# Six whole-unit buffers of x in place of five in thirds, with each load issued behind the store of a full unit

## The chip, the cores and the metric

The kernel runs on one core of one Trainium2 chip. The time is device microseconds of one execution, the median of several runs; the kernel runs its whole input in one launch. Besides these times there is one profiled execution, from which all rows below are taken.

## The reference

The input x has 32 images of 112 x 112 pixels and 96 channels, float32. With _gn a group normalization over 32 groups of 3 channels (mean and variance over all pixels of an image and the 3 channels of a group), the reference is

```python
y = _gn(x)
conv = depthwise_conv_5x5(y, kernel)          # padding SAME, one 5x5 filter per channel
gate = conv * alpha[0, 0] + bias[0, 0]
out = x + (gate * y + y)                      # = x + (alpha*conv + bias + 1) * y
```

## The kernel before, in words

The work is cut into 64 units (UNITS). A unit is one of the 32 groups of channels with 16 of the 32 images. The host lays x out so that a unit is one tile of 128 partitions: a partition holds a row and column position within a strip of the image (with halo rows, so some pixels are there twice), and along the free dimension stand 12 jobs (4 strips x 3 channels), 16 images and 28 patches, float32. That is 12 x 16 x 28 x 4 = 21,504 bytes per partition and 2.7525 MB per unit and direction. Two jobs make a pair; a unit has 6 pairs. In SBUF, x has five slots (X_SLOTS), g (the normalized x) two, t (the gated product) four, taps and weights two each.

What each engine does for unit u:

- SyncE (line 118 on) issues all DMAs, on one queue, in program order. A unit moves in three chunks of four jobs (CHUNKS = 3), each 0.9175 MB in 128 rows of 7,168 bytes. load(u, c) (line 120) fetches a chunk into slot u % 5, and first waits on x_stored of that slot and chunk, that is, until the chunk of the unit five back has been stored. store(u, c) (line 128) waits until the adds of that chunk's pairs are done (pair_added) and writes the chunk out. Each chunk has its own two semaphores. load_taps (line 136) fetches 0.258 MB of filter taps every second unit. The head of the program issues the loads of units 0 to 4 without waiting. Then the loop of line 154 interleaves, in step u: store(u-1, 1), load(u+4, 0), store(u-1, 2), load(u+4, 1), in odd steps the taps, store(u, 0), load(u+4, 2).
- VectorE computes per image the statistics of x (bn_stats, line 229, 16 per unit) and the short chains that make mean and reciprocal root of them (lines 237 to 278), and per pair the gate t = (conv + bias + 1) * g (line 285). Its order is written out by hand (line 325 on): in step u stand the six gates of unit u, between them the sixteen statistics of unit u+3 and the chains of unit u+2. The first statistics of unit u+3 come right behind the first gate of unit u, and wait there for all three chunks of the load (line 227).
- ScalarE scales taps into weights (line 187), takes roots (line 193) and writes g = x * rstd + shift (line 200), one unit ahead of the gates.
- TensorE convolves (line 387), pair by pair, into three PSUM pair buffers, and averages the statistics over partitions (line 354).
- GpSimd adds t to x in place (line 478), which completes a pair of the output; a chunk can be stored when its two pairs are added. It also writes half of g of unit 0.

A gate waits until its buffer of t is free: `if pair >= T_SLOTS: dve.wait_ge(pair_added, pair - T_SLOTS + 1)` (line 284), the add four pairs back.

Of the kernel before, what the change touches and what calls it, by code (L numbers as in the profile page):

```python
# [8 lines left out]
GROUPS = 32  # L9
# [3 lines left out]
P = 128  # L13
# [14 lines left out]
UNITS = GROUPS * UNITS_PER_GROUP  # L28
JOBS = STRIPS * GROUP_CH
JOB = UNIT_IMAGES * PATCHES  # L30
PAIRS = JOBS // 2
CHUNKS = 3
CHUNK_JOBS = JOBS // CHUNKS
CHUNK_PAIRS = CHUNK_JOBS // 2
RUN = 512 // UNIT_IMAGES

X_SLOTS = 5
G_SLOTS = 2
W_SLOTS = 2
T_SLOTS = 4  # L40
FIRST_IMAGES = 8
PSUM_PAIRS = 3
OWN, LEFT, RIGHT = range(3)
# [8 lines left out]
def build(nc, x_in, taps_in, masks_in, alpha_in, bias_in, matrices_in, out):  # L52
# [5 lines left out]
    with ExitStack() as ctx:  # L58
        def sb(name, shape):
            return ctx.enter_context(nc.sbuf_tensor(name, shape, fp32))  # L60

        def sem(name):
            return ctx.enter_context(nc.semaphore(name))

        x = sb("x", [P, X_SLOTS, JOBS, UNIT_IMAGES, PATCHES])
        g = sb("g", [P, G_SLOTS, JOBS, UNIT_IMAGES, PADDED])
        t = sb("t", [P, T_SLOTS, 2 * UNIT_IMAGES, PATCHES])
        taps = sb("taps", [P, W_SLOTS, GROUP_CH, SETS, MAIN])
# [22 lines left out]
        offset_ps = scratch[:, 0, 0:2 * UNIT_IMAGES].rearrange("p (b e) -> p b e", e=2)  # L91
        newton_a, newton_b = scratch[:, 1, 0:UNIT_IMAGES], scratch[:, 2, 0:UNIT_IMAGES]

        x_loaded = [[sem(f"x_loaded{s}_{c}") for c in range(CHUNKS)] for s in range(X_SLOTS)]
        x_stored = [[sem(f"x_stored{s}_{c}") for c in range(CHUNKS)] for s in range(X_SLOTS)]
        taps_loaded = [sem(f"taps_loaded{s}") for s in range(W_SLOTS)]
        constants_loaded = sem("constants_loaded")
        cleared = sem("cleared")
# [15 lines left out]
        pair_added = sem("pair_added")  # L114
# [2 lines left out]

        @block.sync
        def _(sp):
            def load(u, c):  # L120
                slot, visit = u % X_SLOTS, u // X_SLOTS
                if visit:
                    sp.wait_ge(x_stored[slot][c], visit * 16)
                jobs = slice(c * CHUNK_JOBS, (c + 1) * CHUNK_JOBS)
                sp.dma_start(x[:, slot, jobs].rearrange("p n b j -> p (n b j)"),
                             x_in[u, :, c, :]).then_inc(x_loaded[slot][c], 16)

            def store(u, c):
                slot = u % X_SLOTS
                sp.wait_ge(pair_added, u * PAIRS + (c + 1) * CHUNK_PAIRS)  # L130
                jobs = slice(c * CHUNK_JOBS, (c + 1) * CHUNK_JOBS)
                sp.dma_start(out[u, :, c, :],
                             x[:, slot, jobs].rearrange("p n b j -> p (n b j)")
                             ).then_inc(x_stored[slot][c], 16)

            def load_taps(group):
                if group >= W_SLOTS:
                    sp.wait_ge(weights_ready, group - W_SLOTS + 1)
                sp.dma_start(taps[:, group % W_SLOTS].rearrange("p c e m -> p (c e m)"),
                             taps_in[group]).then_inc(taps_loaded[group % W_SLOTS], 16)  # L140

            for c in range(CHUNKS):
                load(0, c)
            sp.dma_start(matrices[:], matrices_in).then_inc(constants_loaded, 16)
            sp.dma_start(masks[:], masks_in).then_inc(constants_loaded, 16)
            sp.dma_start(alpha[:], alpha_in.to_broadcast([P, 1])).then_inc(constants_loaded, 16)
            sp.dma_start(bias[:], bias_in.to_broadcast([P, 1])).then_inc(constants_loaded, 16)
            load_taps(0)
            for u in range(1, X_SLOTS):
                for c in range(CHUNKS):  # L150
                    load(u, c)
                if u == 1:
                    load_taps(1)
            for u in range(UNITS):
                ahead = u + X_SLOTS - 1
                more = u >= 1 and ahead < UNITS
                if u >= 1:
                    store(u - 1, 1)
                if more:
                    load(ahead, 0)  # L160
                if u >= 1:
                    store(u - 1, 2)
                if more:
                    load(ahead, 1)
                if u % 2 == 1 and u // 2 + 2 < GROUPS:
                    load_taps(u // 2 + 2)
                store(u, 0)
                if more:
                    load(ahead, 2)
            store(UNITS - 1, 1)  # L170
            store(UNITS - 1, 2)
            for slot in range(X_SLOTS):
                visits = (UNITS - slot + X_SLOTS - 1) // X_SLOTS
                for c in range(CHUNKS):
                    sp.wait_ge(x_stored[slot][c], visits * 16)

        @block.scalar
        def _(act):
# [41 lines left out]
        def _(dve):  # L220
            STEPS = 6

            def statistics(u, images):
                slot = u % X_SLOTS
                for b in images:
                    if b == 0:
                        for c in range(CHUNKS):
                            dve.wait_ge(x_loaded[slot][c], (u // X_SLOTS + 1) * 16)
                    last = nc.vector.bn_stats(moments[:, u % 2, b].rearrange("p e n -> p (e n)"),  # L229
                                              x[:, slot, :, b, :])  # L230
                    if b == UNIT_IMAGES - 1:
                        last.then_inc(moments_ready, 1)
# [47 lines left out]
            def gate(u, p):  # L280
                pair = u * PAIRS + p
                dve.wait_ge(pair_convolved, pair + 1)
                if pair >= T_SLOTS:
                    dve.wait_ge(pair_added, pair - T_SLOTS + 1)
                nc.vector.scalar_tensor_tensor(  # L285
                    t[:, pair % T_SLOTS],
                    conv[pair % PSUM_PAIRS][:, :, :, 0:PATCHES].rearrange("p n b j -> p (n b) j"),
# [18 lines left out]
            def second_chain(u):  # L306
# [4 lines left out]
                find_shift(u)  # L311

            statistics(0, range(UNIT_IMAGES))
            statistics(1, range(0, 3))
            first_chain(0)
            statistics(1, range(3, 7))
            second_chain(0)
            statistics(1, range(7, UNIT_IMAGES))
# [147 lines left out]
        def _(pool):  # L466
# [5 lines left out]
            for u in range(UNITS):  # L472
                for p in range(PAIRS):
                    pair = u * PAIRS + p
                    pool.wait_ge(pair_gated, pair + 1)
                    xp = x[:, u % X_SLOTS, 2 * p:2 * p + 2].rearrange("p n b j -> p (n b j)")
                    tp = t[:, pair % T_SLOTS].rearrange("p b j -> p (b j)")
                    nc.gpsimd.tensor_tensor(xp, xp, tp, ALU.add).then_inc(pair_added, 1)  # L478


def _lanes():

    halo = [(r, w, False) for r in (-2, -1) for w in range(COLS)]
    halo += [(ROWS + r, w, False) for r in range(HALO) for w in range(COLS)]
    main = [(r, w, True) for w in range(COLS) for r in range(ROWS)]
    return [halo + main, main + halo]


def _columns(job):

    result = []
    for half in range(2):
        if job % 2 == 0:
            pairs = [2 * j + half for j in range(PATCHES)]
        elif half == 0:
            pairs = [4 * i + 1 for i in range(BLOCK)] + [4 * i for i in range(BLOCK)]
        else:
            pairs = [4 * i + 3 for i in range(BLOCK)] + [4 * i + 2 for i in range(BLOCK)]
        result.append(pairs)
    return result  # L500


def _lay_out_x(x):

    import numpy as np
    padded = np.zeros((IMAGES, HEIGHT + 2 * HALO, WIDTH, CHANNELS), x.dtype)
    padded[:, HALO:HALO + HEIGHT] = x
    result = np.empty((GROUPS, UNITS_PER_GROUP, P, JOBS, UNIT_IMAGES, PATCHES), x.dtype)
    for job in range(JOBS):
        strip, c = divmod(job, GROUP_CH)  # L510
        for half, (lanes, pairs) in enumerate(zip(_lanes(), _columns(job))):
            for k, (row, col, _) in enumerate(lanes):
                at = [COLS * h + col for h in pairs]
                a = padded[:, HALO + strip * ROWS + row][:, at, c::GROUP_CH]
                a = a.reshape(UNITS_PER_GROUP, UNIT_IMAGES, PATCHES, GROUPS)
                result[:, :, half * HALF + k, job] = a.transpose(3, 0, 1, 2)
    return result.reshape(UNITS, P, CHUNKS, CHUNK_JOBS * JOB)


def _lay_out_taps(kernel):  # L520
# [78 lines left out]
```

## Time and profile before

| | us |
|---|---|
| median of 3 runs | 1003.38 |
| lowest and highest | 993.36, 1007.71 |
| the profiled execution | 998.62 |
| its span | 996.8 |

The span is the time between the first and the last instruction of the profile; the rest, 1.8 us, lies around it. PE is TensorE's matmuls, DVE VectorE, ACT ScalarE, POOL GpSimd, SPq the DMA issues of SyncE. Lines (L285) are those of the kernel. The TensorE clock was granted at 0.997 of full speed over the span.

### The profile page before, as it was taken

Reading aid. Unit: us, or ns where it says so; the run is one execution under the profiler, and the core shown is the slowest. Engines: PE = TensorE matmul, PEld = TensorE weight load, DVE = VectorE, ACT = ScalarE, POOL = GpSimd, SP = SyncE. Lnnn points to the kernel's source line nnn. Section 1 sums busy time; section 2 is a strip of 40 time slices with the busy share of each in tenths; the row PEclk is TensorE's granted clock in tenths of the full one; section 3 lists DMA queues with packets and bytes.
Section 4 is the critical chain, followed back from the end, with each engine's and each line's share of the span. In section 5 each row is a group of like instructions: output and inputs, shape, how many; then the busy total and the mean of one; then the engine's idle time right before and its main releaser. Section 6 shows DMA issues by size and latency. Waiting matters only on the chain.

```text
span 996.8 us, 32329 instructions
## 1 busy us (share of the span) xinstructions
PE 942.9 (95%) x13824; PEld 619.5 (62%) x13824; DVE 931.1 (93%) x1989; ACT 655.3 (66%) x1178; POOL 808.8 (81%) x396
## 2 busy tenths in 40 slices
PE   0899999999999999999999999999999999999996
PEld 0566655666656666665665665666666666666675
DVE  6899999999999999999999999999999999999963
ACT  2566775766776766775765776766776766676670
POOL 0488887888888888887888887888888888888887
PEclk9999999999999999999999999999999999999998
DMA  8699999999999999999999999999999999999754
GB/s 352 262 362 384 376 369 368 383 387 387 382 368 381 380 381 385 384 371 367 369 371 383 375 389 376 376 382 387 381 382 388 391 376 372 384 379 378 284 204 199
DMA packets 60623, 362.73 MB, mean 364 GB/s; under 512 B 7104, under 2 KB 11328, under 8 KB 60480
## 3 DMA queue, kind: packets, MB, share of 16 engines
q1 hardware_dynamic: 60480, 360.67, 94.4%
q8 instruction: 108, 1.77, 0.7%
q14 instruction: 35, 0.29, 0.1%
HBM read 184.49 MB, written 176.16 MB: 362 GB/s over the span
## 4 chain that ended last, share of the span: by engine, by line
DVE 54%; DMA 27%; issue 8%; PE 5%; POOL 5%; SPq 0%; POOLq 0%; DVEq 0%
DVE moments L229 25%; DVE t L285 23%; DMA x<-x_in 16%; DMA out<-x 11%; POOL x L478 5%; PE conv L387 5%; DVE moments L248 1%; DVE scratch L262 1%; DVE scratch L267 1%; DVE rstd L272 1%; DVE rstd_raw L258 1%; DVE scratch L240 1%; DVE offset L240 0%; PE averages L354 0%; DVE square_sum L253 0%
## 5 line engine op out<-in xcount | busy, mean ns | idle before, releaser
L387 PE MATMUL conv<-g,weights 64*64 64x448 f32 (+1 forms) x12288 | 937.9, 450 | 13.2 <-DVE t L285 9.1
L478 POOL TENSOR_TENSOR x<-x,t 128x896 f32<-128x896 f32 x384 | 803.6, 2100 | 160.2 <-DVE t L285 159.5
L387 PEld LDWEIGHTS conv<-g,weights 64*64 64x64 f32 x12288 | 587.0, 133 | 308.7 <-issue 183.6
L200 ACT ACTIVATE g<-x,shift,rstd 128x336 f32<-128x336 f32 x1016 | 577.1, 662 | 221.5 <-DVE t L285 218.6
L229 DVE BATCH_NORM_STATS2 moments<-x 128x6 f32<-128x336 f32 x1024 | 453.5, 496 | 16.5 <-DMA x<-x_in 16.3
L285 DVE SCALAR_TENSOR_TENSOR t<-conv,bias_plus_one,g 128x896 f32<-128x896 f32 x384 | 436.7, 1137 | 21.2 <-PE conv L387 20.8
L354 PEld LDWEIGHTS averages<-moments,matrices 64*64 64x64 f32 x1024 | 50.0, 136 | 36.1 <-issue 18.8
L193 ACT ACTIVATE std<-averages,eps 128x16 f32<-128x16 f32 x64 | 17.5, 273 | 82.7 <-PE averages L354 82.7
L354 PE MATMUL averages<-moments,matrices 64*64 64x16 f32 x1024 | 46.2, 204 | 24.5 <-DVE moments L229 24.3
L187 ACT ACTIVATE weights<-taps,tap_scale 128x504 f32<-128x504 f32 x96 | 61.4, 704 | 0.0
L354 PEld LDWEIGHTS averages<-square_sum,matrices 64*64 64x64 f32 x512 | 32.3, 134 | 24.4 <-DVE square_sum L253 18.6
L354 PE MATMUL averages<-square_sum,matrices 64*64 64x16 f32 x512 | 34.5, 200 | 8.7 <-DVE square_sum L253 8.3
L469 POOL TENSOR_SCALAR g<-x,rstd,shift 128x336 f32<-128x336 f32 x8 | 4.9, 632 | 23.4 <-DVE shift L277 23.4
L253 DVE TENSOR_REDUCE square_sum<-moments 128x16 f32<-128x64 f32 x64 | 14.1, 220 | 2.2
L248 DVE SCALAR_TENSOR_TENSOR moments<-scratch,offset 128x32 f32<-128x32 f32 x64 | 13.1, 204 | 2.2
L258 DVE RECIPROCAL rstd_raw<-std 128x16 f32<-128x16 f32 x64 | 15.0, 235 | 0.0
L267 DVE SCALAR_TENSOR_TENSOR scratch<-scratch,rstd_raw 128x16 f32<-128x16 f32 x64 | 11.7, 182 | 2.2
L262 DVE SCALAR_TENSOR_TENSOR scratch<-averages,rstd_raw 128x16 f32<-128x16 f32 x64 | 11.7, 182 | 2.2
L272 DVE SCALAR_TENSOR_TENSOR rstd<-scratch,rstd_raw 128x16 f32<-128x16 f32 x64 | 11.1, 174 | 2.2
L277 DVE SCALAR_TENSOR_TENSOR shift<-averages,rstd 128x16 f32<-128x16 f32 x64 | 11.1, 174 | 2.2
L240 DVE TENSOR_TENSOR scratch<-moments,averages 128x32 f32<-128x32 f32 x64 | 12.5, 195 | 0.2 <-PE averages L354 0.2
L240 DVE TENSOR_TENSOR offset<-moments,averages 128x32 f32<-128x32 f32 x64 | 12.0, 187 | 0.0
(11 smaller groups left out, 7.2 us busy)
## 6 DMA issues: line engine op xcount, KB each, us to landing
x<-x_in SPq DMA_DIRECT2D x192, 896.0 KB, 7.7
out<-x SPq DMA_DIRECT2D x192, 896.0 KB, 7.1
taps<-taps_in SPq DMA_DIRECT2D x32, 252.0 KB, 8.0
matrices<-matrices_in SPq DMA_DIRECT2D x1, 64.0 KB, 7.6
masks<-masks_in SPq DMA_DIRECT2D x1, 1.5 KB, 7.1
alpha<-alpha_in SPq DMA_DIRECT2D x1, 0.5 KB, 7.7
bias<-bias_in SPq DMA_DIRECT2D x1, 0.5 KB, 7.8
```

The lines of the kernel that those rows point to most:

```text
L187: last = nc.scalar.activation(blocks[:, :, :, 0:MAIN], taps[:, slot], ACT.Copy, scale=tap_scale[:, variant:variant + 1])
L200: last = nc.scalar.activation(g[:, u % G_SLOTS, :, b, 1:1 + PATCHES], x[:, u % X_SLOTS, :, b, :], ACT.Identity, scale=rstd[:, u % 2, b:b + ...
L229: last = nc.vector.bn_stats(moments[:, u % 2, b].rearrange("p e n -> p (e n)"), x[:, slot, :, b, :])
L240: last = nc.vector.tensor_tensor(into, moments[:, u % 2, :, :, 1], mean_ps.unsqueeze(2).to_broadcast([P, UNIT_IMAGES, 2]), ALU.subtract)
L248: nc.vector.scalar_tensor_tensor(moments[:, u % 2, :, :, 0], offset_ps, float(BN_COUNT), offset[:], ALU.mult, ALU.mult).then_inc(dve_step, 1)
L258: nc.vector.reciprocal(rstd_raw[:], std[:]).then_inc(dve_step, 1)
L262: nc.vector.scalar_tensor_tensor(newton_a, var_ps, EPS, rstd_raw[:], ALU.add, ALU.mult).then_inc(dve_step, 1)
L267: nc.vector.scalar_tensor_tensor(newton_b, newton_a, -0.5, rstd_raw[:], ALU.mult, ALU.mult).then_inc(dve_step, 1)
L285: nc.vector.scalar_tensor_tensor(t[:, pair % T_SLOTS], conv[pair % PSUM_PAIRS][:, :, :, 0:PATCHES].rearrange("p n b j -> p (n b) j"), bias ...
L354: return nc.tensor.matmul(columns[into * HALF:(into + 1) * HALF], matrices[inputs, matrix, :], values[inputs], start=start, stop=stop)
L387: return nc.tensor.matmul(conv[pair % PSUM_PAIRS][into * HALF:(into + 1) * HALF, j, :, first:last], weights[inputs, u // UNITS_PER_GROUP % ...
L478: nc.gpsimd.tensor_tensor(xp, xp, tp, ALU.add).then_inc(pair_added, 1)
```

## The change

x gets six slots and t three. A unit is loaded by one transfer and stored by one, each of 2.7525 MB in 128 rows of 21,504 bytes; only the last unit is still stored in three parts. In step u of the loop SyncE waits until all six pairs of unit u are added, issues the store of unit u and right behind it the load of unit u+5. That goes into the slot of unit u-1, whose store was issued one step earlier, and waits on that store. The taps follow behind the load. The head issues the loads of units 0 to 5. The statistics wait for one semaphore instead of three. The arrays in DRAM have the same content in the same order under a shape of one chunk fewer dimensions.

```diff
-CHUNKS = 3
-CHUNK_JOBS = JOBS // CHUNKS
-CHUNK_PAIRS = CHUNK_JOBS // 2
+LAST_STORES = 3
-X_SLOTS = 5
+X_SLOTS = 6
-T_SLOTS = 4
+T_SLOTS = 3
...
-            def load(u, c):
+            def load(u):
                 slot, visit = u % X_SLOTS, u // X_SLOTS
                 if visit:
-                    sp.wait_ge(x_stored[slot][c], visit * 16)
-                jobs = slice(c * CHUNK_JOBS, (c + 1) * CHUNK_JOBS)
-                sp.dma_start(x[:, slot, jobs].rearrange("p n b j -> p (n b j)"),
-                             x_in[u, :, c, :]).then_inc(x_loaded[slot][c], 16)
-
-            def store(u, c):
-                slot = u % X_SLOTS
-                sp.wait_ge(pair_added, u * PAIRS + (c + 1) * CHUNK_PAIRS)
-                jobs = slice(c * CHUNK_JOBS, (c + 1) * CHUNK_JOBS)
-                sp.dma_start(out[u, :, c, :],
-                             x[:, slot, jobs].rearrange("p n b j -> p (n b j)")
-                             ).then_inc(x_stored[slot][c], 16)
+                    sp.wait_ge(x_stored[slot], visit * 16)
+                sp.dma_start(x[:, slot].rearrange("p n b j -> p (n b j)"),
+                             x_in[u]).then_inc(x_loaded[slot], 16)
+
+            def store(u):
+                sp.wait_ge(pair_added, (u + 1) * PAIRS)
+                sp.dma_start(out[u], x[:, u % X_SLOTS].rearrange("p n b j -> p (n b j)")
+                             ).then_inc(x_stored[u % X_SLOTS], 16)
+
+            def store_part(u, c):
+                sp.wait_ge(pair_added, u * PAIRS + (c + 1) * PAIRS // LAST_STORES)
...
-            for u in range(UNITS):
+            for u in range(UNITS - 1):
                 ahead = u + X_SLOTS - 1
-                more = u >= 1 and ahead < UNITS
-                if u >= 1:
-                    store(u - 1, 1)
-                if more:
-                    load(ahead, 0)
-                if u >= 1:
-                    store(u - 1, 2)
-                if more:
-                    load(ahead, 1)
-                if u % 2 == 1 and u // 2 + 2 < GROUPS:
+                store(u)
+                if u >= 1 and ahead < UNITS:
+                    load(ahead)
+                if u % 2 == 0 and u // 2 + 2 < GROUPS:
                     load_taps(u // 2 + 2)
-                store(u, 0)
-                if more:
-                    load(ahead, 2)
-            store(UNITS - 1, 1)
-            store(UNITS - 1, 2)
+            for c in range(LAST_STORES):
+                store_part(UNITS - 1, c)
...
-                        for c in range(CHUNKS):
-                            dve.wait_ge(x_loaded[slot][c], (u // X_SLOTS + 1) * 16)
+                        dve.wait_ge(x_loaded[slot], (u // X_SLOTS + 1) * 16)
```

## Rows read from the trace of the kernel before

**Rows 1.** The page's head: span, and busy time and share of each engine.
```profile
span 996.8 us, 32329 instructions
...
PE 942.9 (95%) x13824; PEld 619.5 (62%) x13824; DVE 931.1 (93%) x1989; ACT 655.3 (66%) x1178; POOL 808.8 (81%) x396
```

**Rows 2.** The page's groups by line: operation, count, busy us, mean ns, idle before.
```profile
L478 POOL TENSOR_TENSOR x<-x,t 128x896 f32<-128x896 f32 x384 | 803.6, 2100 | 160.2 <-DVE t L285 159.5
...
L229 DVE BATCH_NORM_STATS2 moments<-x 128x6 f32<-128x336 f32 x1024 | 453.5, 496 | 16.5 <-DMA x<-x_in 16.3
L285 DVE SCALAR_TENSOR_TENSOR t<-conv,bias_plus_one,g 128x896 f32<-128x896 f32 x384 | 436.7, 1137 | 21.2 <-PE conv L387 20.8
```

**Rows 3.** The chain that ended last: shares by engine, then pieces (start us, us, what).
```profile
DVE 54%; DMA 27%; issue 8%; PE 5%; POOL 5%; SPq 0%; POOLq 0%; DVEq 0%
...
111.61 2.12 POOL x L478
...
113.74 5.59 DMA out<-x
...
119.34 9.84 DMA x<-x_in
...
129.31 0.11 DVE moments L229
```

**Rows 4.** The list of waits: us in total, times, longest us; then SyncE's queue.
```profile
DVE moments L229 <- DMA x<-x_in: 16.3, 21, 1.4
...
DVE t L285 <- POOL x L478: 0.3, 1, 0.3
...
SPq L132 <- POOL x L478: 494.8, 192, 27.2
SPq L125 <- DMA out<-x: 318.8, 174, 4.1
```

**Rows 5.** The timeline: start us, us, what, idle time before it and its releaser.
```profile
500.22 1.15 DVE L285 SCALAR_TENSOR_TENSOR t<-conv,bias_plus_one,g 128x896 f32<-128x896 f32 x1
...
503.58 0.34 SPq L132 DMA_DIRECT2D out<-x  x1
...
509.40 0.33 SPq L125 DMA_DIRECT2D x<-x_in  x1
...
514.85 1.15 DVE L285 SCALAR_TENSOR_TENSOR t<-conv,bias_plus_one,g 128x896 f32<-128x896 f32 x1
...
516.08 4.16 POOL L478 TENSOR_TENSOR x<-x,t 128x896 f32<-128x896 f32 x2 [1.22 <-DVE t L285]
...
516.75 1.13 DVE L285 SCALAR_TENSOR_TENSOR t<-conv,bias_plus_one,g 128x896 f32<-128x896 f32 x1
...
518.22 0.34 SPq L132 DMA_DIRECT2D out<-x  x1
...
519.22 1.33 DVE L229 BATCH_NORM_STATS2 moments<-x 128x6 f32<-128x336 f32 x3 [1.34 <-DMA x<-x_in]
...
970.94 1.15 DVE L285 SCALAR_TENSOR_TENSOR t<-conv,bias_plus_one,g 128x896 f32<-128x896 f32 x1 [1.15 <-PE conv L387]
```

**Rows 6.** Stretches: us, busy (count) of PE, PEld, DVE, ACT, POOL, clock, DMA share, GB/s.
```profile
20.00:36.00 16.00, 8.44 (x62) 5.02 (x64) 15.37 (x48) 8.84 (x17) 4.91 (x8) 1.00 1.01 419
200.00:300.00 100.00, 97.88 (x1456) 64.17 (x1452) 97.12 (x211) 69.80 (x126) 84.60 (x41) 1.00 0.99 381
...
960.00:980.00 20.00, 20.00 (x287) 16.62 (x283) 10.56 (x14) 9.08 (x16) 18.05 (x10) 1.00 0.47 193
```

**Rows 7.** DMA, 992 to 996.8 us in 40 slices; then all stores: issues and landing.
```profile
GB/s 0 0 0 0 0 0 0 0 0 0 0 0 836 119 597 358 418 538 239 657 60 777 179 478 478 299 597 60 717 239 0 0 0 0 0 0 0 0 0 0
...
L132 SPq DMA_DIRECT2D out<-x x192: 332/344/348, 44.5 to 992.6; - x192
...
DMA to landing us min/median/max: 3.5/7.1/9.3
```

**Rows 8.** The page's DMA queues: packets, MB, share of 16 engines.
```profile
q8 instruction: 108, 1.77, 0.7%
```

More of the change, by code:

```diff
@@ L92, in build @@
         newton_a, newton_b = scratch[:, 1, 0:UNIT_IMAGES], scratch[:, 2, 0:UNIT_IMAGES]
-        x_loaded = [[sem(f"x_loaded{s}_{c}") for c in range(CHUNKS)] for s in range(X_SLOTS)]
-        x_stored = [[sem(f"x_stored{s}_{c}") for c in range(CHUNKS)] for s in range(X_SLOTS)]
+        x_loaded = [sem(f"x_loaded{s}") for s in range(X_SLOTS)]
+        x_stored = [sem(f"x_stored{s}") for s in range(X_SLOTS)]
+        ends_stored = [sem(f"ends_stored{c}") for c in range(LAST_STORES)]
         taps_loaded = [sem(f"taps_loaded{s}") for s in range(W_SLOTS)]
@@ L119, in _ @@
         def _(sp):
-            def load(u, c):
+            def load(u):
                 slot, visit = u % X_SLOTS, u // X_SLOTS
                 if visit:
-                    sp.wait_ge(x_stored[slot][c], visit * 16)
-                jobs = slice(c * CHUNK_JOBS, (c + 1) * CHUNK_JOBS)
-                sp.dma_start(x[:, slot, jobs].rearrange("p n b j -> p (n b j)"),
-                             x_in[u, :, c, :]).then_inc(x_loaded[slot][c], 16)
-            def store(u, c):
-                slot = u % X_SLOTS
-                sp.wait_ge(pair_added, u * PAIRS + (c + 1) * CHUNK_PAIRS)
-                jobs = slice(c * CHUNK_JOBS, (c + 1) * CHUNK_JOBS)
-                sp.dma_start(out[u, :, c, :],
-                             x[:, slot, jobs].rearrange("p n b j -> p (n b j)")
-                             ).then_inc(x_stored[slot][c], 16)
+                    sp.wait_ge(x_stored[slot], visit * 16)
[7 more added lines that the diff above has]
+                sp.wait_ge(pair_added, u * PAIRS + (c + 1) * PAIRS // LAST_STORES)
+                size = JOBS // LAST_STORES
+                sp.dma_start(out[u, :, c * size * JOB:(c + 1) * size * JOB],
+                             x[:, u % X_SLOTS, c * size:(c + 1) * size].rearrange("p n b j -> p (n b j)")
+                             ).then_inc(ends_stored[c], 16)
             def load_taps(group):
@@ L140, in load_taps @@
                              taps_in[group]).then_inc(taps_loaded[group % W_SLOTS], 16)
-            for c in range(CHUNKS):
-                load(0, c)
+            load(0)
             sp.dma_start(matrices[:], matrices_in).then_inc(constants_loaded, 16)
@@ L149, in _ @@
             for u in range(1, X_SLOTS):
-                for c in range(CHUNKS):
-                    load(u, c)
+                load(u)
                 if u == 1:
                     load_taps(1)
-            for u in range(UNITS):
+            for u in range(UNITS - 1):
                 ahead = u + X_SLOTS - 1
-                more = u >= 1 and ahead < UNITS
-                if u >= 1:
-                    store(u - 1, 1)
-                if more:
-                    load(ahead, 0)
-                if u >= 1:
-                    store(u - 1, 2)
-                if more:
-                    load(ahead, 1)
-                if u % 2 == 1 and u // 2 + 2 < GROUPS:
-                    load_taps(u // 2 + 2)
-                store(u, 0)
-                if more:
-                    load(ahead, 2)
-            store(UNITS - 1, 1)
-            store(UNITS - 1, 2)
+                store(u)
+                if u >= 1 and ahead < UNITS:
+                    load(ahead)
+                if u % 2 == 0 and u // 2 + 2 < GROUPS:
+                    load_taps(u // 2 + 2)
+            for c in range(LAST_STORES):
+                store_part(UNITS - 1, c)
             for slot in range(X_SLOTS):
-                visits = (UNITS - slot + X_SLOTS - 1) // X_SLOTS
-                for c in range(CHUNKS):
-                    sp.wait_ge(x_stored[slot][c], visits * 16)
+                visits = (UNITS - 1 - slot + X_SLOTS - 1) // X_SLOTS
+                sp.wait_ge(x_stored[slot], visits * 16)
+            for c in range(LAST_STORES):
+                sp.wait_ge(ends_stored[c], 16)
         @block.scalar
@@ L226, in statistics @@
                     if b == 0:
-                        for c in range(CHUNKS):
-                            dve.wait_ge(x_loaded[slot][c], (u // X_SLOTS + 1) * 16)
+                        dve.wait_ge(x_loaded[slot], (u // X_SLOTS + 1) * 16)
                     last = nc.vector.bn_stats(moments[:, u % 2, b].rearrange("p e n -> p (e n)"),
@@ L516, in _lay_out_x @@
                 result[:, :, half * HALF + k, job] = a.transpose(3, 0, 1, 2)
-    return result.reshape(UNITS, P, CHUNKS, CHUNK_JOBS * JOB)
+    return result.reshape(UNITS, P, JOBS * JOB)
 def _lay_out_taps(kernel):
@@ L593 @@
            for n, a in arrays.items()]
-    shape = (UNITS, P, CHUNKS, CHUNK_JOBS * JOB)
+    shape = (UNITS, P, JOBS * JOB)
     out = nc.dram_tensor("out", shape, mybir.dt.float32, kind="ExternalOutput").ap()
```

## The prediction

> **What bounds the kernel now.** I read the page's busy shares first [rows 1]. TensorE is busy 95% and VectorE 93%, so two engines look like the bound. The groups by line [rows 2] say what VectorE does: 384 gates of 1.137 us (436.7 us) and 1024 statistics (453.5 us). The timeline of two units [rows 5] gives its pace: a unit's last gate (pair 5) starts at 500.22 and that of the next unit at 514.85, with no idle time before either. So 14.63 us per unit is VectorE's floor when nothing holds it. TensorE is faster where it is alone: at 970.94 there are no statistics any more, and a gate of 1.15 us follows an idle 1.15 us that a matmul ends: 2.30 us a pair, 13.8 us a unit, so it isn't the bound in the middle (its busy share includes waiting in a full pipeline).
>
> The list of waits [rows 4] shows the only thing that lifts VectorE off that floor in the middle: statistics wait 16.3 us in all, 21 times, for x from the DMA queue. The chain that ended last [rows 3] runs through DMA for 27% of the span, and its pieces in order of time show the loop: an add on GpSimd (2.12), the store of that third of a unit (5.59), the load into the same place (9.84), then the statistics. The last rows of [rows 5] are one such wait: the gate ends at 516.75 + 1.13 = 517.88, statistics follow only at 519.22, after an idle 1.34. The stretch from 200 to 300 us [rows 6] says why the transfers are so slow to land: the 16 DMA engines are busy 0.99 of the time at 381 GB/s. A unit moves 2 x 2.7525 MB of x and, every second unit, 0.258 MB of taps: 5.634 MB, or 14.8 us at 381 GB/s. So VectorE's floor (14.63) and the DMA engines' (14.8) nearly coincide, and the kernel sits on both. That leaves at most 16.3 us to win: 998.6 - 16.3 = 982.3 us, since 14.63 us a unit isn't touched by the change.
>
> My sum is made against the profiled execution: 998.62 us, span 996.8. It lies 0.5% below the median of the runs (1003.38) and inside their spread.
>
> **The change, part by part.**
>
> *What it removes.* The load no longer waits for the store just ahead of it, but for the one a unit earlier. SyncE's 174 waits for a store, 318.8 us in all [rows 4], go: a store of a whole unit lands within about 9 us and is asked for 14.6 us after its issue. 384 transfers of x become 128 and a few; SyncE's issue time was no bound. The three waits of the statistics become one; where x has landed they show no idle time today, so nothing.
>
> *What it moves, and this decides.* Call T(u) the moment the last add of unit u is done and SyncE issues the store behind it. Before, T(u) found two thirds of unit u already on their way and the first third of the load as well; behind T(u) came one third of a store, two thirds of a load and one third of the next store, 3.67 MB. After, the whole store of u and the whole load of u+5, 5.505 MB, are issued at T(u), and the first statistics of unit u+5 are due right after the first gate of unit u+2. How far off is that? In [rows 5] the store behind the last add is issued at 503.58 and the gate in question, two unit starts later, ends at 517.88: 14.30 us. This distance is set by VectorE's order and isn't changed. (In this very case the load landed 1.34 late: 15.64 us after T.)
>
> So the question is whether store and load together are through in 14.30 us. From the rows:
> 1. From issue to the first byte: the last store is issued at 992.6 [rows 7]; in the slices of 0.12 us bytes first stand in the 13th, from 993.44 on. 0.85 to 0.95 us.
> 2. The bytes. In the stretch of loads alone (20 to 36 us) the engines move 419 GB/s; in that of stores alone (960 to 980) 193 GB/s at a busy share of 0.47, 411 GB/s while busy [rows 6]. 2.7525/0.411 + 2.7525/0.419 = 6.70 + 6.57 = 13.27 us. If alternation of both kinds costs what it costs now (381), it is 14.45 us; at the best of both it is 13.1.
> 3. Raggedness over 16 engines: bytes of that last store of 0.9175 MB stand in the 13th to the 30th slice, which end at 995.6. They seem to be put down where a row of 7,168 bytes starts (whole rows in single slices), and a row takes 7,168 bytes / (419/16 GB/s) = 0.27 us, so the engines were busy until about 995.85: 2.4 us, where 0.9175/0.411 is 2.23. 0.2 us.
> 4. The instruction loads of queue 8: 108 of them, 0.7% of 16 engines' span [rows 8], so 0.007 x 996.8 x 16 / 108 = 1.03 us each on one DMA engine, one every 9.2 us. A transfer has landed when its slowest engine has, so a burst that takes 13.3 us carries on average 1.4 of them, and one alone delays it. 0 to 1 us; I take 0.9, as few bursts can escape.
> 5. Last byte to count to statistics: the store landed 3.5 us after its issue, 996.1 to 996.2, some 0.3 after its last row; in the chain [rows 3] 0.13 us lie between a landing (119.34 + 9.84 = 129.18) and the statistics (129.31). Together 0.45, taken as 0.5 us.
>
> Sum: 0.9 + 13.27 + 0.2 + 0.9 + 0.5 = 15.8 us. Ends: 0.9 + 13.1 + 0.5 = 14.5, and 0.9 + 14.45 + 1.0 + 0.5 = 16.85.
>
> *From there to a wait.* A wait before unit v's statistics pushes everything of unit v on, so the next unit's deadline moves by the same amount, since its T lies ahead of the wait. So two neighbouring waits sum to 15.8 - 14.3 = 1.5 us, 0.75 a unit in the mean (evenly or one long and one none). The first unit loaded behind a store is unit 6, and statistics of unit 63 are the last: 58 units, 43 us of waits in place of 16.3. 998.6 - 16.3 + 43 = 1025 us. By the ends: 58 x 0.1 = 6 us gives 988, 58 x 1.275 = 74 us gives 1056.
>
> *The taps* (0.258 MB, 0.6 us) are now issued behind the load, so they aren't in the burst's way; it ends about 15.2 us after T with them, and the next store's first byte moves 15.5 us after T. Nothing, with little to spare; where that cover fails it adds up to 0.6 us to every other burst, inside the upper end.
>
> *Three buffers of t for four.* A gate now waits for the add three pairs back. Three pairs are 3 x 2.44 = 7.3 us, a gate and its add 1.14 + 2.10 = 3.2 [rows 2], so the add three back has ended some 4 us before the gate; the wait for adds is 0.3 us in total today [rows 4]. Nothing; were the cover gone, VectorE would go at GpSimd's pace of 2.1 us a pair, still below its own.
>
> *Ends.* At the start, units 0 to 2 load in the same order at the same rate; one more unit is fetched ahead, which nobody waits for. At the end the last unit is stored in thirds as before, and no loads compete. Nothing.
>
> **A page of the skill that speaks for the other side.** 419 GB/s in [rows 6] comes from transfers of 0.9 MB that are queued behind each other. The Trainium skill, "DMA: Bandwidth & Descriptors", section "Bandwidth", asks for transfers of 1 MiB and more, and its fit under "Anatomy of one DMA" (for the GpSimd path) is 2.0 us plus bytes over 436 GB/s. By that a store and a load in one pipelined burst would be an estimated 2.0 + 12.6 = 14.6 us, hence waits of 0.15 us a unit and a time of about 991 us. It is an estimate from the page's figures; no row here shows a transfer of that size, and none of my terms uses it.
>
> **Rivals.**
> - *Long pure stretches run clean* (the other side, not slower). Today the engines lose 9% to the mix: 381 against 411 to 419. With eight long rows of one kind on each DMA engine, the loss goes, and if the instruction loads also fall on engines that were early, the burst is 14.5 to 15.5 us. Time 982 to 1016. It decides at 15.55 us: below that the waits stay under 36 us and the time within 2%. For it: the rates of [rows 6]. Against it: item 4, and a loss that may lie in the sharing of memory and not in the change of kind.
> - *The mix costs as now, and the slowest engine on top.* 16.3 to 16.9 us, 1.0 to 1.3 us a unit: 1040 to 1058. For it: 381 GB/s wherever both kinds are in the queue.
> - *The change doesn't do what it says*: the load still waits for a store, if the store of a unit ago is late. It would have to take over 14.6 us; the longest of today's third takes 9.3 [rows 7] behind two others. Excluded, unless the burst itself grows past a unit; then the engines are the bound at 14.8 us a unit and the time is today's.
>
> **How the numbers follow.** Forecast (burst 15.5 to 16.3 us, 1016 to 1040): 0.46, centre 1025 us. Clean: 0.36. Mix and slowest engine: 0.15. Something that isn't in this sum makes it faster by over 2%, below 978.6 us: 0.03, as VectorE's floor allows 982.3. Slower by over 2% is above 1018.6: nearly all of the forecast and the third case, 0.57; within 2%, about what a measurement of this kernel can tell from no change: 0.40. The range is 988 to 1050: the forecast, nearly all of the clean case and half of the high one.
>
> **What would show it.** In the changed kernel's list of waits, statistics waiting for the load of x: about 43 us in some 40 to 58 waits, none over 2 us; the chain with no store but a store and load in one, in each loop GpSimd, 15 us of DMA, statistics; SyncE waiting for adds only; in slices the DMA engines below 0.99 with gaps once a unit; unit floor 14.63 still there where no wait falls; no wait of the gate on GpSimd. Wrong if the waits are under 36 us, if landing of the load is under 15 us after the store's issue, or if VectorE's own unit isn't 14.63.

## The result, and the profile after

| | before | after |
|---|---|---|
| median, us (4 runs each) | 999.69 | 1047.13 |
| lowest and highest | 993.36, 1007.71 | 1046.73, 1048.02 |
| the profiled execution | 998.62 | 1046.8 |
| its span | 996.8 | 1045.0 |

The kernel before has one run more here than in the table ahead of the prediction. The ratio is 1.047, 95% interval 1.039 to 1.056: slower. The profiled executions differ by 48 us. First the page of the changed kernel: span and busy shares, GB/s in 40 slices, two DMA queues, the chain by engine, the group of the statistics.

```profile
span 1045.0 us, 32009 instructions
...
PE 953.1 (91%) x13824; PEld 593.9 (57%) x13824; DVE 933.0 (89%) x1989; ACT 655.2 (63%) x1178; POOL 808.5 (77%) x396
...
GB/s 365 291 238 364 378 349 366 355 342 355 384 350 357 355 356 355 369 365 346 377 357 342 367 357 355 373 361 354 352 361 366 351 359 370 350 357 356 354 187 239
...
q1 hardware_dynamic: 23904, 360.66, 86.2%
q8 instruction: 108, 1.77, 0.7%
...
DVE 41%; DMA 40%; POOL 8%; PE 5%; issue 4%; SPq 1%; POOLq 0%; DVEq 0%
...
L220 DVE BATCH_NORM_STATS2 moments<-x 128x6 f32<-128x336 f32 x1024 | 453.6, 496 | 63.6 <-DMA x<-x_in 63.3
```

Against [rows 1, 2, 8] the work of each engine is the same (DVE 933.0 us for 931.1), and of VectorE's idle time only that before the statistics has grown, from 16.5 to 63.6 us. Instruction loads (q8) are the same 108. The list of waits says who ended it (us in total, times, longest), for VectorE and then for SyncE's queue:

```profile
DVE moments L220 <- DMA x<-x_in: 63.3, 45, 2.4
```

```profile
SPq L128 <- POOL x L469: 918.5, 63, 46.3
```

63.3 - 16.3 = 47.0 of the 48 us stand in this one wait. SyncE now waits for adds alone; its waits for a store of [rows 4] are gone, as the change says. The chain in order of time, one loop of it:

```profile
508.83 2.11 POOL x L469
...
510.96 0.34 SPq L128
...
511.35 16.15 DMA x<-x_in
...
527.52 0.04 DVE moments L220
```

An add, a store issued at 510.96, the load issued behind it at 511.35, 16.15 us until it has landed, and at once the statistics. And VectorE's timeline at the end of the next unit:

```profile
527.52 1.33 DVE L220 BATCH_NORM_STATS2 moments<-x 128x6 f32<-128x336 f32 x3 [1.13 <-DMA x<-x_in]
...
539.20 1.15 DVE L276 SCALAR_TENSOR_TENSOR t<-conv,bias_plus_one,g 128x896 f32<-128x896 f32 x1
...
541.10 1.13 DVE L276 SCALAR_TENSOR_TENSOR t<-conv,bias_plus_one,g 128x896 f32<-128x896 f32 x1
543.29 1.33 DVE L220 BATCH_NORM_STATS2 moments<-x 128x6 f32<-128x336 f32 x3 [1.07 <-DMA x<-x_in]
```

Statistics begin at 527.52 after a wait of 1.13, the unit's last gate starts at 539.20, the next unit's first at 541.10, and at 543.29 comes the next wait, 1.07. Between the two waits, from 527.52 to 543.29 - 1.07 = 542.22, VectorE has no idle time: its own unit is 14.70 us here, near the 14.63 of [rows 5]. The load's landings after their issue (minimum, median, maximum), and two stretches in the form of [rows 6]:

```profile
DMA to landing us min/median/max: 9.5/16.1/38.2
```

```profile
20.00:36.00 16.00, 8.54 (x66) 5.31 (x70) 15.36 (x49) 8.50 (x16) 4.92 (x8) 1.00 1.01 432
200.00:300.00 100.00, 93.51 (x1384) 58.84 (x1380) 91.96 (x198) 65.88 (x120) 79.77 (x39) 1.00 0.90 357
```

Loads alone run at 432 GB/s (419 before), so the long rows are a little cheaper. In the middle the engines are busy 0.90 and move 357 GB/s: most of them stand still once a unit (0.4 us after the last add, 1.2 of the 16 have a packet under way, by the trace's DMA packets, mean of units 3 to 54). They are not the bound; the time from the last add to the landing is.

What is issued behind the last add of a unit I call a burst. To see its time as a sum, I took from the trace the 16 counts by which each load's landing is told, one per DMA engine (where a load comes in thirds, those of its last third), and their distance in us from the end of the last add; means over the bursts behind units 3 to 55. The other kernels of the table are the experiments below.

```
kernel           median engine   third last   last engine   period of a unit
after                15.00          15.28        16.53          15.77
e4_short_store       13.94          14.20        15.48          15.27
e1_thirds            15.33          15.58        16.84          15.97
e2_alternate         15.91          16.56        17.67          16.51
g1_early_sixth       14.62          15.03        16.42          15.74
g2_early_half        12.77          13.92        14.68          14.90
f4_late_load         11.70          13.24        14.31          14.80
g4_tiny_store         9.29           9.65        10.40          14.62
```

In the changed kernel 14 engines are done within 0.3 us of the median, by these means, and the last comes 1.5 us after it (1.94 at most); in 4 of the 53 bursts three engines are late by more than 0.6 us.

### The profile page after: what moved, and what is told of

The parts are those of the page before. It is cut to its first block, busy times and chain, and to the rows that moved or that the text cites. A ratio compares the mean times of both kernels' runs of the same rounds, so it can differ in the third digit from the quotient of the medians.

```text
span 1045.0 us, 32009 instructions
## 1 busy us (share of the span) xinstructions
PE 953.1 (91%) x13824; PEld 593.9 (57%) x13824; DVE 933.0 (89%) x1989; ACT 655.2 (63%) x1178; POOL 808.5 (77%) x396
## 4 chain that ended last, share of the span: by engine, by line
DVE 41%; DMA 40%; POOL 8%; PE 5%; issue 4%; SPq 1%; POOLq 0%; DVEq 0%
DMA x<-x_in 39%; DVE moments L220 19%; DVE t L276 19%; POOL x L469 8%; PE conv L378 5%; DMA bias<-bias_in 1%; SPq L128 1%; DVE moments L239 1%; DVE scratch L253 1%; DVE scratch L258 1%; DVE rstd L263 1%; DVE rstd_raw L249 0%; DVE scratch L231 0%; DVE offset L231 0%; PE averages L345 0%
## 5 line engine op out<-in xcount | busy, mean ns | idle before, releaser
L378 PEld LDWEIGHTS conv<-g,weights 64*64 64x64 f32 x12288 | 554.7, 132 | 362.8 <-issue 225.0
L220 DVE BATCH_NORM_STATS2 moments<-x 128x6 f32<-128x336 f32 x1024 | 453.6, 496 | 63.6 <-DMA x<-x_in 63.3
L231 DVE TENSOR_TENSOR scratch<-moments,averages 128x32 f32<-128x32 f32 x64 | 12.5, 195 | 0.2 <-PE averages L345 0.2
```

The costliest lines, as they stand in the source:

```text
L231: last = nc.vector.tensor_tensor(into, moments[:, u % 2, :, :, 1], mean_ps.unsqueeze(2).to_broadcast([P, UNIT_IMAGES, 2]), ALU.subtract)
L378: return nc.tensor.matmul(conv[pair % PSUM_PAIRS][into * HALF:(into + 1) * HALF, j, :, first:last], weights[inputs, u // UNITS_PER_GROUP % ...
```

## The experiments

Each ratio below is to the kernel before, run again beside it (medians 1002 to 1003 us). My theory A: the time from the last add to the landing of what is issued behind it is too long for the 14.3 us that VectorE leaves, and half of the excess is paid per unit. Rival B: a transfer of 2.75 MB is itself slow to land.

**e1_thirds: the same order, three transfers in place of each one.**

```diff
-                sp.dma_start(x[:, slot].rearrange(...), x_in[u]).then_inc(x_loaded[slot], 16)
+                for c in parts:
+                    sp.dma_start(x[:, slot, c * size:(c + 1) * size].rearrange(...),
+                                 x_in[u, :, c * size * JOB:(c + 1) * size * JOB]).then_inc(x_loaded[slot][c], 16)
```

The store likewise.

> The changed kernel with each store and each load of a unit cut into three transfers of 0.9175 MB, issued at the same moment and in the same order (three of the store, then three of the load). Theory A (what counts is the time from the last add to the landing of 5.5 MB that are issued together: start 0.85 us, 16 rows per DMA engine, about 0.9 us where a DMA engine goes over from the store to the load, a late slowest engine, the end): the burst stays at 16.7 us within 0.3, rows of 7,168 bytes being a little dearer, and the time 1045 to 1065 us. Rival B (a transfer of 2.75 MB is itself slow to land, the size is what costs): back to 995 to 1010 us.

Measured 1060.02 us, ratio 1.056 (1.051 to 1.061), waits 75.1 us:

```profile
DVE moments L228 <- DMA x<-x_in: 75.1, 54, 2.7
```

Rival B falls: small transfers don't bring the time back, they cost 0.3 us more per burst (table), 13 us in all. The DMA view of this kernel from 500 to 520 us, slices of 0.5 us, shows a burst well (busy tenths, then GB/s):

```profile
DMA  9999899999999978999999999999950005989999
GB/s 430 459 444 373 359 459 444 430 401 401 387 401 229 215 186 315 430 463 416 387 430 387 416 430 459 444 401 393 355 215 29 16 16 229 430 358 373 444 445 430
```

The engines run at some 410 GB/s, but fall to 229, 215, 186 and 315 for 2 us in the middle, where they go over from the store to the load. 2 us x (1 - 236/410) is 0.85 us lost. At the end, slices with 29, 16 and 16 GB/s: an engine moves 410/16 = 26 GB/s, so for 1.5 us about one engine alone is still at work, while the others stand. In the trace of the changed kernel I followed the rows of the burst issued at 510.96, joined to engines by their start and end times. Most rows take 0.80 to 0.85 us; at the change of kind one takes up to 1.59, or two share about that excess. One load of queue 8 (16 KB, 0.93 us) falls between two rows of one engine, and in that burst one engine alone is late, 1.3 us behind the next.

**e2_alternate: store, load, store, load, store, load.**

```diff
-                store(u)
-                if u >= 1 and ahead < UNITS:
-                    load(ahead)
+                for c in range(LAST_STORES):
+                    store(u, [c])
+                    if u >= 1 and ahead < UNITS:
+                        load(ahead, [c])
```

> As the kernel in thirds, but issued store, load, store, load, store, load at the same moment: five changes of kind in the burst instead of one. Theory A with 0.9 us for each change: burst up by up to 3.6 us, time up to 1150 us. If changes of kind cost little and the excess rows are something else (memory shared by both kinds whenever both are under way), the burst stays within 0.5 us, 1045 to 1065 us. Rival B: as the kernel in thirds, 995 to 1010 us.

Measured 1090.30 us, 1.087 (1.081 to 1.093), waits:

```profile
DVE moments L229 <- DMA x<-x_in: 99.7, 45, 3.9
```

Four more changes of kind make the last engine 0.83 us later and the median one 0.58. So a change costs, but 0.15 to 0.2 us on average here, not the 0.85 of the single one; neither of the two sizes that I had written fits. Why one change costs 0.8 us and four more so little isn't shown.

**e3_six_slots: the kernel before with X_SLOTS = 6 and T_SLOTS = 3 alone**, so that loads fetch u+5 and stand where those of u+4 stood.

```diff
-X_SLOTS = 5
+X_SLOTS = 6
-T_SLOTS = 4
+T_SLOTS = 3
```

> The kernel before with nothing changed but six slots of x and three of t: loads stand where they stood in the order, but for one unit later, so the deadline is a unit (14.6 us) further off. Theory A: no wait of the statistics that comes from the landing of one burst; either the DMA engines are the bound at 5.634 MB / 381 GB/s = 14.8 us a unit (990 to 998 us), or 381 GB/s was only what was asked for and the time goes to VectorE's floor, 982 to 986 us. Rival: the slots or the buffers of t themselves cost, then 1000 us or more.

Measured 1047.91 us, 1.043 (1.037 to 1.048). A miss: neither of theory A's two numbers. A deadline a unit further off bought nothing, and the cause isn't the changed kernel's. SyncE's waits and a stretch:

```profile
SPq L125 <- DMA out<-x: 701.8, 171, 5.9
SPq L132 <- POOL x L478: 120.5, 51, 21.5
```

```profile
200.00:300.00 100.00, 94.28 (x1392) 60.52 (x1388) 92.10 (x196) 69.58 (x126) 80.66 (x39) 1.00 0.99 353
```

SyncE waits 701.8 us for stores where it waited 318.8, and for adds 120.5 where it waited 494.8: the load is asked for as soon as its buffer's store has landed, and the next store stands in the program behind that wait. The DMA engines are busy 0.99, at 353 GB/s. The time lies in the rival's range (1000 us or more); the next two runs take that rival apart.

**e4_short_store: the changed kernel without 2 of 12 jobs in the store**, which leaves a sixth of the output unwritten.

```diff
-                sp.dma_start(out[u], x[:, u % X_SLOTS].rearrange(...)
+                sp.dma_start(out[u, :, :10 * JOB], x[:, u % X_SLOTS, :10].rearrange(...)
```

> The changed kernel, which stores only 10 of a unit's 12 jobs (the last unit is stored whole); the rest of the output isn't written. The burst is shorter by 0.459 MB, 1.1 us at 411 GB/s. Theory A with half of the lateness per unit: waits 63.3 - 58 x 0.55 = 31 us, time about 1015 us (1008 to 1022). If the waits come from anything else than the length of the burst (order on SyncE, latency of the load), they stay near 63 us and the time near 1047.

Measured 1017.94 us, 1.014 (1.009 to 1.018), waits 33.3 us (expected 31):

```profile
DVE moments L220 <- DMA x<-x_in: 33.3, 48, 1.4
```

The burst is 1.05 us shorter and the period 0.50 us: half of the burst's change comes out per unit, as theory A has it.

**f1_three_t: the kernel before with three buffers of t alone.**

```diff
-T_SLOTS = 4
+T_SLOTS = 3
```

> The kernel before with three buffers of t for four, nothing else: the part of the change that the kernel with six slots shared besides the slots. Theory A (buffers of t cost nothing): 995 to 1010 us, the wait of the gate on GpSimd stays under 3 us. Rival (the 44 us of the kernel with six slots come from the buffers of t): about 1045 us.

Measured 1005.49 us against 1002.14 (10 and 13 runs), 1.003 (1.000 to 1.006). The buffers of t aren't what e3 lost; the list of waits has no wait of the gate for GpSimd at all.

**f2_spare_slot: six slots, but the load still of u+4**, into a buffer stored a unit earlier.

```diff
 # against e3_six_slots
-            for u in range(1, X_SLOTS):
+            for u in range(1, X_SLOTS - 1):
...
-                ahead = u + X_SLOTS - 1
+                ahead = u + X_SLOTS - 2
```

> The kernel before with six slots and three buffers of t, but loads fetch u+4 as before, so that a chunk goes into a slot that was stored a unit earlier and SyncE doesn't wait for the store it has just issued. Theory C (the kernel with six slots lost its time because its loads ran ahead until SyncE always waited for a store and the DMA engines stood in a closed loop of four transfers of both kinds, at 350 GB/s; the pace of the adds protects the kernel before from that): the landing of the load comes earlier by the store's landing less what is queued, and the time depends on whether the queue then mixes more: 983 to 1015 us. Rival D (a sixth slot costs by itself, by where it lies in SBUF): about 1045 us.

Measured 991.33 us, 0.990 (0.985 to 0.995). SyncE in the loop waits for adds alone:

```profile
SPq L132 <- POOL x L478: 762.2, 192, 27.1
```

So the sixth slot as such costs nothing (rival D falls). Used as a spare it takes the store's landing out of the loop and gains 1%, within the 2% that counts here as the same; used to fetch further ahead (e3) it loses 4%. That fits theory C. Why the engines move only 353 GB/s in e3's loop and 380 here, at the same busy share, isn't shown.

**f3_mid_load: store in thirds, whole load behind the first third.**

```diff
-                store(u)
+                store(u, [0])
                 if u >= 1 and ahead < UNITS:
                     load(ahead)
...
+                store(u, [1])
+                store(u, [2])
```

> The changed kernel, but the store of a unit goes out in thirds as its adds are done, and the load of unit u+5, one transfer, is issued behind the first third instead of behind the last: same slots, same sizes of load, two changes of kind a unit. The load is then asked for some 9.7 us before the last add of the unit. Theory A (only the burst behind the last add counts): no lateness; 982 to 990 us if the DMA engines manage a unit in 14.6 us, else their pace, up to 1015. Rival D (sixth slot costs by itself): 1040 us or more.

Measured 1056.72 us, 1.056 (1.050 to 1.062): a miss, theory A allowed 1015 at most. By its number it is rival D's case, but f2 has the same six slots and 991 us. SyncE's waits and the chain:

```profile
SPq L123 <- DMA out<-x: 731.0, 57, 14.7
SPq L131 <- POOL x L476: 163.5, 68, 37.1
```

```profile
514.46 2.12 POOL x L476
...
516.59 14.98 DMA out<-x
...
531.65 10.36 DMA x<-x_in
```

The load of u+5 needs the last third of u-1, which queues behind the load before. The thirds of the store are then issued at 516.11 in one go, they land 14.98 us later in the chain, and only then is the next load issued (531.65). It is the closed loop of e3 again, about 15.9 us a turn.

**f4_late_load: the same store in thirds, and the load last**, where the changed kernel has it.

```diff
 # against the changed kernel
-                store(u)
+                store(u, [0])
+                store(u, [1])
+                store(u, [2])
                 if u >= 1 and ahead < UNITS:
                     load(ahead)
```

> As the kernel with the load in the middle, but the load stands where the changed kernel has it, right behind the last store. Behind the last add stand a third of a store and the whole load, 3.67 MB in place of 5.5. Theory A: the burst is 16.7 less two thirds of a store (4.5 us), plus what is left of earlier stores, about 12.5 us, under the 14.3 us: waits under 5 us and 982 to 992 us. Rival (what costs is that load and store of whole units are issued once a unit, whatever stands behind the last add): near 1045 us.

Measured 990.08 us, 0.990 (0.983 to 0.996), waits and stretch:

```profile
DVE moments L227 <- DMA x<-x_in: 7.8, 14, 1.4
```

```profile
200.00:300.00 100.00, 98.64 (x1471) 65.18 (x1466) 97.72 (x208) 70.88 (x128) 84.77 (x41) 1.00 1.00 386
```

Against the changed kernel only this differs: two thirds of the store leave when their adds are done, and not at the end of the unit. (That its store goes in thirds isn't the gain: by e1 thirds cost a little.) All that the change lost comes back; 990 us is also 1% under the kernel before, as f2 is, which is within 2%. But the burst isn't the 12.5 us that I expected: the table has 14.31 for the last engine (median 11.70). The engines no longer stand still (1.00 busy, 386 GB/s), so, as I read it, what one loses it carries into the next burst. It is just in time.

**g1_early_sixth and g2_early_half: part of the store early, the rest with the load.** All work is done.

```diff
-                sp.wait_ge(pair_added, (u + 1) * PAIRS)
-                sp.dma_start(out[u], ...)
+                for c, (first, last) in enumerate(((0, EARLY), (EARLY, PAIRS))):
+                    sp.wait_ge(pair_added, u * PAIRS + last)
+                    sp.dma_start(out[u, :, 2 * first * JOB:2 * last * JOB], ...)
```

EARLY is 1 or 3.

> The changed kernel, but the first pair of a unit (a sixth) is stored as soon as it is added; the other five and the load of u+5 follow behind the last add as before. All work is done. Theory A (the time from the last add to the landing of what is issued behind it): 0.459 MB less there, 1.1 us, as in the kernel that left out two jobs: about 1017 us (1008 to 1025), waits about 33 us. If the DMA engines' sum of work were the limit instead, nothing would change: 1045 us.

Measured 1045.47 us, 1.044 (1.038 to 1.050):

```profile
DVE moments L225 <- DMA x<-x_in: 59.6, 48, 2.6
```

The sixth is a miss, and its time is the one written for the rival, that the sum of the DMA engines' work is the limit. That rival falls with the next run, which moves the same bytes in 996 us.

> The same with the first three pairs stored early: 1.38 MB, 3.3 us less behind the last add, 13.4 us, under the 14.3 us that VectorE leaves. Theory A: waits under 10 us, 983 to 995 us. If the early half, which stands behind the load of the unit before, holds up the next burst by more than 1 us, 995 to 1010 us.

Measured 996.07 us, 0.994 (0.991 to 0.997), waits:

```profile
DVE moments L225 <- DMA x<-x_in: 12.2, 23, 1.5
```

It is the second of the two cases written: the burst took 14.68 us to the last engine, not 13.4. In g1 the median engine gained 0.38 us and the last one only 0.11. Leaving bytes out (e4) and sending them earlier aren't the same: the early sixth queues behind the load before and is still under way when the next burst begins. 0.4 us after the last add, 7.4 of the 16 engines have a packet under way in g1, where it was 1.2 in the changed kernel, so there is less of a pause in which a late engine could catch up. With a half sent early the gain comes; nothing between a sixth and a half was run.

**g3_between: the load between the second and the last third.**

```diff
 # against f4_late_load
                 store(u, [1])
-                store(u, [2])
                 if u >= 1 and ahead < UNITS:
                     load(ahead)
...
+                store(u, [2])
```

> The store in thirds and the whole load of u+5 between the second and the third third: issued some 4.9 us before the last add, and behind stores that are a unit old. The load then lands some 5 us earlier against its deadline than in the kernel with the load last (990 us, waits 7.8 us), and the store of the last third stands behind it. Theory E (two conditions: the load waits for a store of a unit ago that has surely landed, and what is issued at the last add isn't needed within 14.3 us): waits under 3 us, 982 to 988 us. If the load falls into the closed loop of the kernel with the load after the first third (there it waited 731 us for the store ahead of it), 1040 us or more.

Measured 997.81 us, 0.998 (0.994 to 1.001): a miss, theory E isn't enough. SyncE waits for stores again, since the last third stands behind the load; the loop closes part of the time:

```profile
SPq L123 <- DMA out<-x: 392.3, 56, 9.0
```

**g4_tiny_store: the changed kernel with 1 of 12 jobs in the store**; the other eleven stay unwritten.

```diff
-                sp.dma_start(out[u], x[:, u % X_SLOTS].rearrange(...)
+                sp.dma_start(out[u, :, :JOB], x[:, u % X_SLOTS, :1].rearrange(...)
```

> The changed kernel, which stores only one of a unit's 12 jobs (the last unit whole); the rest of the output isn't written. Eleven twelfths of the store's 6.7 us go. Theory A: no wait of the statistics, 982 to 985 us, VectorE's floor and the ends. The landing of the load after its issue: 16.1 - 6.1 = 10.0 us if the store's bytes alone are gone, about 9 us if the excess of the rows where a DMA engine goes over from the store to the load goes as well.

Measured 979.61 us (2 runs), no wait of the statistics. Landing of the load after its issue, and a stretch:

```profile
DMA to landing us min/median/max: 9.0/10.1/38.1
```

```profile
200.00:300.00 100.00, 99.18 (x1485) 67.28 (x1484) 98.69 (x211) 70.98 (x128) 86.38 (x42) 1.00 0.58 220
```

10.1 us, as the store's bytes alone account for: what is lost at the change and by the late engine stays even with a store of 0.23 MB. VectorE is busy 98.69 of 100 us: this is its floor with this order. This run also ties the late engine to the instruction loads of queue 8. In 3 of its 53 bursts no such load falls, and there the last engine is 0.29 us behind the median (0.40 at most); in the 41 with one load it is 1.20.

## Why the prediction was right, and which terms were short

The time, 1047.13 us, lies 3 us inside the range of 988 to 1050, and the direction and the wait were as forecast. It lies outside the forecast proper (burst 15.5 to 16.3 us, 1016 to 1040, centre 1025): two items of the burst were too small.

- **Bound now.** VectorE's 14.63 us and at most 16 us to win: g4 and f4 agree (979.6, 990.1 us). The other half, that the DMA engines have a floor of 14.8 us beside it, stays open: no kernel that moves all the bytes went under f4's 14.80 us a unit, which is 5.634 MB at 381 GB/s, with its engines busy 1.00 (386 GB/s from 200 to 300 us, 384 from 500 to 600).
- **The step that decides** (5.5 MB behind the last add, 14.3 us to land): right, by 47.0 of 48 us in that one wait, by e4 and by f4. The transfer's size isn't it (e1).
- **The sum of the burst, 15.8 us, was short by 0.9.** Measured 16.53 to the last engine and 0.13 to the statistics, 16.66. Of the items, start and end held (in the burst issued at 510.96 the first row starts 0.85 us after it, and from the end of the last row, 527.06, to the statistics it is 0.46), and the median engine needed 15.13 with them where mine come to 14.87: item 2 had no price for the change from store to load, 0.85 us, about half made good by rows of 0.80 us, 16 of which are 12.8 us where I had 13.27. Item 4, the slowest engine, was the main miss: 1.5 us for 0.9. I had set a load of 16 KB at 1.03 us and rounded down; behind the median the last engine is late by more than one such load, and each of the 53 bursts has one or two such loads in it.
- **From the burst to the time**: (16.66 - 14.30)/2 = 1.18 us above 14.62, a unit of 15.80; measured 15.77. For e4 15.27 and 15.27, for e1 15.95 and 15.97. For g1 it gives 15.75 and 15.74 was measured; for e2, whose TensorE clock was granted at 0.98, 16.37 against 16.51. The rule of two neighbouring waits held, but for 0.14 us in e2. With 16.66 it gives 68 us of waits; 63.3 were measured, 43 forecast. They stood in 45 places, inside the 40 to 58; the longest was 2.4, over the 2 that I allowed.
- **T buffers, ends**: nothing that shows (f1: 0.3%). **The taps** "with little to spare" weren't tried alone; g1 shows how little spare there is.
- **Clean rival**: the stretches do run clean, 432 GB/s for loads, but the change of kind and the late engine are not in it. **High rival** (16.3 to 16.9 us, 1040 to 1058): this is where the measurement lies, by its number and by half of its reason: the slowest engine comes on top, but the bytes don't go at 381 GB/s throughout (16 rows of 0.80 us and 0.85 us once for the change make 403). **The buffer's wait** never binds in the changed kernel, as said; it does in e3, f3 and g3.
- **The estimate from the Trainium skill** ("DMA: Bandwidth & Descriptors", "Anatomy of one DMA"), 14.6 us and 991 us, is 2.1 us short of the measured burst; the page fits it on transfers issued by GpSimd, and here SyncE issues. Its advice of 1 MiB and more ("Bandwidth") agrees with e1 in sign: whole units beat thirds by 0.3 us in 17, 1%. The same page ("Queues, rings and completion order") has each DMA engine take turns between the queues that have work for it, at whole packets. The load of 16 KB that stands for 0.93 us between two of the eight rows that one engine moves of a load agrees that the queues take turns; how many rows make a packet no run here shows.

## What to carry to other kernels

Don't hold a store back to make it a larger transfer: what is issued with the needed load stands ahead of it (1047 us, where the same bytes sent as they were ready took 990). What leaves early helps only as far as it has passed when the burst begins: a sixth gained next to nothing (g1), a half nearly all (g2). Count from the last producer to the landing on the slowest DMA engine, with the change of kind in it, and hold it against the consumer's deadline. A spare buffer is worth most where it takes the store's landing out of the load's way (f2, f4); where it is spent on fetching further ahead and the issuing engine must wait for a store it has just queued, the wait closes a loop that is slower than what it replaced (e3, f3).

## What the runs showed of the hardware that I had not expected

- Going over from a store to a load cost the DMA engines about 0.85 us once per burst (e1's slices: 236 GB/s for 2 us), with five changes in place of one only 0.6 to 0.8 us more in all (e2).
- In the changed kernel the last of 16 engines was 1.5 us behind the median in the mean, and each burst had one or two instruction loads of 16 KB in it. In g4, bursts without such a load were late by 0.29 us, with one by 1.20.
- A busy share of 0.99 to 1.00 went with 353 GB/s (e3), 381 (before) and 386 (f4). It doesn't say that the DMA engines are at their limit.
